# One attention and feed-forward block: the start of the loads, the order of the ScalarE copies, the place of the FFN weight loads and sums, the V banks, and the last layer-norm moments are changed

## The diff under test

- The first half of the first ctx chunk stays on SyncE's queue and the second half goes onto ScalarE's queue, ahead of its small loads; the first two chunks of x go onto ScalarE's queue too.
- TensorE turns the identity matrix into a free bank, 10 times before the turn of Wk and 6 times after it.
- ScalarE copies the turned second chunk of x (wave 3) before it takes the root of the second group of variances, no longer behind it.
- The three loads of the FFN weights (1 MB each) are issued after the first load of maxima, no longer among the stores of waves 0 to 2.
- The sums of absolute values of these weights are taken in six halves within steps 1 to 3, not in three pieces before step 0; TensorE adds the halves.
- The V projections exchange their two pairs of banks (even chunks in banks 2 and 3, odd ones in 4 and 5), the first exponentials wait for three V chunks, and the maxima's unit in bank 5 moves from unit 0 to unit 2.
- The moments of the last four tiles' layer norm go from VectorE to GpSimd; VectorE's and GpSimd's later steps on them come one or two bodies later.

```diff
 K_EXP = R_TERMS + 3
-MAX_BANKS = (5, 0, 1, 0, 1, 5, 0, 1)
+MAX_BANKS = (0, 1, 5, 0, 1, 5, 0, 1)
...
 LOADS = 9
+WARM_TURNS = (10, 6)
+SUM_STEPS = ((1, 1), (1, 6), (2, 1), (2, 6), (3, 1), (3, 4))
...
         wd_nat = sb("wd_nat", [P, EH, I])
-        w_sum = sb("w_sum", [P, 3])
+        w_sum = sb("w_sum", [P, 2, 3])
+        last_tmp = sb("last_tmp", [P, 3, TILES - EARLY])
...
-            return pairs[2 if n % 2 == 0 else 1]
+            return pairs[1 if n % 2 == 0 else 2]
...
             eng.dma_start(w_nat[:, n, :, :], w_nat_src(w)).then_inc(w_loaded[n], 16)
+        def load_half_c(eng, half):
+            at = slice(half * CT // 2, (half + 1) * CT // 2)
+            eng.dma_start(c_in[:, 0, at, :], c_tiles[:, at, :]).then_inc(c_loaded[0], 16)
...
             load_w(sp, W_K, Wk)
-            load_c(0)
-            load_x(sp, 0)
+            load_half_c(sp, 0)
             load_c(1)
-            load_x(sp, 1)
...
             store_parts(0)
-            load_ffn(sp, 0)
...
             store_parts(1)
-            load_ffn(sp, 1)
...
             load_k_stack(At(1))
-            load_ffn(sp, 2)
...
             load_max(At(0))
+            for n in range(3):
+                load_ffn(sp, n)
...
                 pool.tensor_tensor(rows, rows, bo_row[:, :].unsqueeze(1).to_broadcast([P, 2, E]), ALU.add).then_inc(bo_added, 1)
+            def last_moments():
+                a, b, c = (last_tmp[:, row, :] for row in range(3))
+                at = slice(EARLY, TILES)
+                pool.wait_ge(bn_ready, B)
+                steps.did(pool.tensor_tensor(a, bn_all[:, at, 1], bn_all[:, at, 4], ALU.add))
+                steps.did(pool.tensor_tensor(b, bn_all[:, at, 1], bn_all[:, at, 4], ALU.subtract))
+                steps.did(pool.tensor_tensor(c, bn_all[:, at, 2], bn_all[:, at, 5], ALU.add))
+                steps.settle()
+                steps.did(pool.tensor_scalar(ln[:, MEAN, at], a, 0.5, 0.0, ALU.mult, ALU.add))
+                steps.did(pool.tensor_scalar(c, c, 1.0 / E, LN_EPS, ALU.mult, ALU.add))
+                steps.did(pool.tensor_tensor(b, b, b, ALU.mult))
+                steps.settle()
+                steps.did(pool.tensor_scalar(b, b, 0.25, 0.0, ALU.mult, ALU.add))
+                steps.settle()
+                pool.tensor_tensor(ln[:, VAR, at], c, b, ALU.add).then_inc(ve_c_ready, 1)
...
                     x_integers(t + XQ_SLOTS)
-                if t == 1:
+                if t == 2:
...
                 if t == 3:
+                    last_moments()
+                if t == 4:
...
         def _(act):
+            load_half_c(act, 1)
+            load_x(act, 0)
...
                 act.dma_start(bq_col[:, :], bq.rearrange("(h p) -> p h", p=P)).then_inc(small_loaded, 16)
+            load_x(act, 1)
...
             high(1)
+            out_of_turn(3)
             deviation(1)
-            out_of_turn(3)
...
                     act.wait_ge(ffn_loaded, 48)
-                    act.wait_ge(kq_done, 2 * TURNS)
...
                     act.wait_ge(abs_summed, n)
-                w = (wgu_nat[:, 0, :, :], wgu_nat[:, 1, :, :], wd_nat[:, :, :])[n]
-                act.activation(abs_junk, w.rearrange("p a e -> p (a e)"), ACT.Abs, accum_out=w_sum[:, n:n + 1]).then_inc(abs_summed, 1)
+                w = (wgu_nat[:, 0, :, :], wgu_nat[:, 1, :, :], wd_nat[:, :, :])[n // 2].rearrange("p a e -> p (a e)")
+                act.activation(abs_junk[:, 0:I], w[:, n % 2 * I:(n % 2 + 1) * I], ACT.Abs,
+                               accum_out=w_sum[:, n % 2, n // 2:n // 2 + 1]).then_inc(abs_summed, 1)
...
                     exps(At(s), u)
+                    if (s, u) in SUM_STEPS:
+                        abs_sum(SUM_STEPS.index((s, u)))
...
-            for n in range(3):
-                abs_sum(n)
...
                 if m == "k":
-                    pe.wait_ge(c_loaded[n], 16)
+                    pe.wait_ge(c_loaded[n], 32 if n == 0 else 16)
...
+            def keep_warm(count):
+                for _ in range(count):
+                    pe.transpose(bank(6)[:, 0:P], identf[:, :], identf[:, :])
+            keep_warm(WARM_TURNS[0])
             turn_weight(W_K, 4)
+            keep_warm(WARM_TURNS[1])
...
                     exp_unit(s, u)
+                    if n == 0 and u == MAX_BANKS.index(5):
+                        pe.wait_ge(v_stored, CHUNKS)
...
                     if u == 6 and n == 3:
-                        pe.wait_ge(abs_summed, 3)
+                        pe.wait_ge(abs_summed, 6)
                         pe.wait_ge(x2_ready, 1)
-                        pe.matmul(bank(7)[:, 0:3], ones[:, :], w_sum[:, :], start=True, stop=True).then_inc(sums_spread, 1)
+                        pe.matmul(bank(7)[:, 0:3], ones[:, :], w_sum[:, 0, :], start=True, stop=False)
+                        pe.matmul(bank(7)[:, 0:3], ones[:, :], w_sum[:, 1, :], start=False, stop=True).then_inc(sums_spread, 1)
...
                         turn_max(At(0))
-            pe.wait_ge(v_stored, CHUNKS)
+            pe.wait_ge(v_stored, CHUNKS - 1)
...
             statistics(At(B - 1))
-            body(At(3))
-            dve.wait_ge(bn_ready, B)
-            moments(slice(EARLY, TILES))
+            for t in (3, 4):
+                body(At(t))
             furthest(At(B - 1))
-            body(At(4))
-            body(At(5))
+            for t in (5, 6):
+                body(At(t))
             x_scales(slice(EARLY, TILES), 2)
+            body(At(7))
             h_scales(slice(EARLY, TILES))
-            with dve.Fori(0, (TILES - 8) // 2) as i:
+            with dve.Fori(0, (TILES - 10) // 2) as i:
...
                 for c in range(2):
-                    body(At(6 + c, i, 2))
-            steps.leave((TILES - 8) // 2)
+                    body(At(8 + c, i, 2))
+            steps.leave((TILES - 10) // 2)
```

## What the kernel has to compute

```python
def bitlinear(x, w):
    return act_quant(x) @ weight_quant(w).T      # rows to 8-bit integers, weights to -1, 0, 1 by mean(abs(w))
def xattn(q, k, v, mask):
    qh, kh, vh = (heads(a @ W.T + b) for a, W, b in ((q, Wq, bq), (k, Wk, bk), (v, Wv, bv)))
    attn = softmax(where(valid, qh @ kh.T * 16 ** -0.5, -inf))
    return merge(attn @ vh) @ Wo.T + bo
x = x + xattn(layernorm(x), ctx, ctx, mask)
y = layernorm(x)
x = x + bitlinear(square(relu(bitlinear(y, Wg))) * bitlinear(y, Wu), Wd)
```

## Where the time went without the edit

| what | value |
|---|---|
| time, median of 3 runs | 292.23 us |
| the profiled execution | 292.16 us |
| its span | 290.2 us |
| PE (TensorE) busy | 243.9 us (84%) |
| DVE (VectorE) busy | 216.5 us (75%) |
| ACT (ScalarE) busy | 182.2 us (63%) |
| POOL (GpSimd) busy | 120.5 us (42%) |
| moved by DMA | 30.15 MB |

### One profiled run, no edit

One profiled execution on the slowest core, in us unless ns is written; L12 is line 12 of the kernel. 1 busy time (PEld: TensorE's weight loads), 2 busy tenths in 40 slices (PEclk: granted clock), 3 DMA queues, 4 the chain that ended last, 5 costly groups with the idle time before them and its releaser, 6 DMA issues.

```text
span 290.2 us, 5872 instructions
## 1 busy us (share of the span) xinstructions
PE 243.9 (84%) x1881; PEld 151.2 (52%) x1890; DVE 216.5 (75%) x426; ACT 182.2 (63%) x293; POOL 120.5 (42%) x201
## 2 busy tenths in 40 slices
PE   1896999499799999999999999988877584888853
PEld 0553455277455676657666666645444342544432
DVE  0469985477868889796978788765459997899992
ACT  2172953650266766666786867686599583788850
POOL 9211243332021314584764412256326852666431
PEclk9999999979989999999999999999999997999999
DMA  5976999997014524444253524000000010011101
GB/s 159 358 243 200 271 281 297 239 227 233 0 50 113 111 65 115 106 114 111 82 115 80 109 64 111 1 3 2 2 0 18 21 37 18 19 36 36 36 27 45
DMA packets 44808, 30.15 MB, mean 104 GB/s; under 512 B 3936, under 2 KB 44528, under 8 KB 44784
## 3 DMA queue, kind: packets, MB, share of 16 engines
q1 hardware_dynamic: 44224, 29.84, 38.6%
q10 hardware_dynamic: 560, 0.01, 0.1%
HBM read 21.31 MB, written 8.39 MB: 102 GB/s over the span
## 4 chain that ended last, share of the span: by engine, by line
PE 45%; DVE 18%; issue 13%; ACT 6%; DMA 6%; POOL 5%; SPq 4%; DVEq 1%; POOLq 0%; ACTq 0%
PE banks L852 9%; PE banks L865 8%; PE banks L829 7%; PE banks L796 5%; PE banks L1006 4%; DVE q_stack L1273 4%; PE banks L902 4%; DMA q_parts<-split 3%; SPq L349 2%; POOL xn L552 2%; DMA c_in<-in_ctx 2%; DVE neg_max L1152 2%; PE banks L878 2%; PE banks L784 2%; ACT split L661 1%
## 5 line engine op out<-in xcount | busy, mean ns | idle before, releaser
L661 ACT ACTIVATE split<-banks 128x512 f32<-128x512 f32 x128 | 72.9, 594 | 46.8 <-PE banks L852 46.0
L1152 DVE TENSOR_REDUCE neg_max<-banks 128x2 f32<-128x512 f32 x128 | 84.6, 686 | 19.7 <-PE banks L829 18.5
L829 PE MATMUL banks<-k_stack,q_stack 97*128 97x256 bf16 x256 | 50.2, 278 | 4.7 <-DVE neg_max L1152 4.5
L852 PE MATMUL banks<-q_stack,k_stack 99*128 99x256 bf16 x256 | 50.0, 279 | 4.5 <-DVE v_all L1122 1.9
L965 PE MATMUL banks<-c_tr,c_in 128*128 128x512 bf16 x119 | 32.1, 390 | 16.7 <-DVE q_stack L1273 9.5
L865 PE MATMUL banks<-split,xn 128*32 128x256 f32 x512 | 34.3, 385 | 0.7 <-ACT split L661 0.7
L852 PEld LDWEIGHTS banks<-q_stack,k_stack 99*128 99x128 bf16 x256 | 20.2, 99 | 25.2 <-ACT split L661 13.1
L552 POOL TENSOR_SCALAR xn<-k_stack 128x1024 bf16<-128x1024 f32 x16 | 16.8, 1048 | 36.4 <-ACT k_stack L724 36.4
L829 PEld LDWEIGHTS banks<-k_stack,q_stack 97*128 97x128 bf16 x256 | 25.1, 100 | 11.8 <-DVE neg_max L1152 5.5
L444 POOL TENSOR_SCALAR split<-rest 128x512 bf16<-128x512 f32 x16 | 11.9, 749 | 36.2 <-DVE rest L1110 36.0
L965 PEld LDWEIGHTS banks<-c_tr,c_in 128*128 128x128 bf16 x128 | 10.3, 100 | 29.6 <-DVE q_stack L1273 12.2
(11 more groups left out here) (123 smaller groups left out, 413.3 us busy)
## 6 DMA issues: line engine op xcount, KB each, us to landing
k_parts<-split SPq DMA_DIRECT2D x8, 384.0 KB, 3.9
k_stack<-k_parts SPq DMA_DIRECT2D x16, 192.0 KB
k_stack<-k_parts SPq DMA_DIRECT2D x48, 64.0 KB
q_parts<-split SPq DMA_DIRECT2D x8, 384.0 KB, 5.6
q_stack<-q_parts SPq DMA_DIRECT2D x16, 192.0 KB
q_stack<-q_parts SPq DMA_DIRECT2D x48, 64.0 KB
c_in<-in_ctx SPq DMA_DIRECT2D x4, 512.0 KB, 8.7
x_all<-in_x SPq DMA_DIRECT2D x4, 512.0 KB, 9.3
```

The source lines that it names most:

```text
L661: act.activation(probs[:, u, :], bank(2 + u % 2), ACT.Exp, scale=SCALE).then_inc(exp_done, 1)
L829: ins = pe.matmul(bank(max_bank(s, u))[:, k * S:(k + 1) * S], q_stack[0:K_MAX, slot, h, qt * P:(qt + 1) * P], k_stack[0:K_MAX, slot, h, :] ...
L852: ins = pe.matmul(bank(2 + u % 2)[:, k * S:(k + 1) * S], k_stack[0:K_EXP, slot, h, kt * P:(kt + 1) * P], q_stack[0:K_EXP, slot, h, :], sta ...
L1152: dve.tensor_reduce(neg_max[:, s.mod(2), u // 4, 2 * (u % 4):2 * (u % 4) + 2], bank(max_bank(s, u)).rearrange("p (k n) -> p k n", k=2), AX ...
```

## Forecast, written ahead of the run

Up to about 60 us engines waiting on one another and a nearly full DMA queue bound it, then TensorE, and VectorE in the bodies. Savings of 2 + 1 + 5 + 1 + 2 + 1 - 1 = 11 us gave 281.2 us, within 276.5 to 287.

## Timing with the edit

Change in run time: -3.1%.

The changed kernel took 282.79 us, the median of 10 runs (280.55 to 283.78), and the kernel before 293.07 us in runs taken at the same time. The ratio is 0.969 with a 95% interval of 0.9644 to 0.9736: 9.1 us less (7.7 to 10.4).

A forecast was written before the change was run, and what follows sets the result against it.

The forecast's parts named there:

- The largest term, the store queue: Last wave: ScalarE's 5.6 us wait for a slot goes, as the store lands in time without 3 MB of weights; 5 us.
- 1 us more for the clock: Stretch from 57 us: the idle stretch went before a low clock of 0.72; 1 us back.
- The prediction's 11 us for the transfer of 3 MB: Store queue: 3 MB of FFN weights were put at some 11 us of transfer at the rates of the rows.
- The bodies: Feed-forward bodies from 230 us, VectorE busy 11.06 us of 12: seven small operations fewer there give 1 us.
- The start: First projections and first chunk: a running TensorE and earlier landing save time, but VectorE's first normalisation waits for x; 2 us.
- The copy ahead of the root: Wave 3: TensorE's wait of 2.9 us for the copy goes, but VectorE is nearly full there; 1 us.
- The V banks: TensorE's wait of 1.9 us for V goes, and part of the 0.79 clock behind it; 2 us.
- The half sums: Six half sums enter ScalarE's steps, where it has gaps; 1 us against the change.
- The prediction's way to the other side: Steps: maxima and first half sum wait behind the weights, holding TensorE, and VectorE eats the projections' gain; 296 us, slower 0.05.

## Looking back

### Why the prediction was right, and which of its terms were wrong

The forecast was 281.2 us, within 276.5 to 287, and 282.79 us was measured. The direction and the size were right, but the terms were off in opposite ways and made up for each other, so the close number is in part luck.

**What made the kernel faster.** No single part gives the 9.1 us: five parts of the change each shortened a stretch, by 0.4 to 4 us, and the largest of them by the traces is the FFN weights' leaving the store queue. The means of the few profiles with a part's old code against those with its new code give: the FFN weights 4.0 us, the last four tiles' layer norm moved off VectorE and spread over later bodies 2.8 us, the V banks 2.1 us, the start of the loads 1.7 us, ScalarE's earlier copy 0.4 us, and 0.6 us lost by the half sums. That is 10.4 us, against 9.1 us (7.7 to 10.4) by the time. The times of single parts put another one first, and of the two parts that were tried alone only this one was clear of the scatter: the layer norm alone on the kernel before took 6.1 us off (3.9 to 8.3; 285.34 us against 291.65); put back alone in the changed kernel, it cost 3.0 us by the ratios (285.02 us) and lengthened the stretch from the first body to the tenth from 42.1 to 45.3 us. The FFN weights alone took off 0.4 us, and cost 2.1 us when put back. Both parts stand by their traces; which of them is the larger is not settled.

**The largest term, the store queue: over-sized, and the step that failed.** The prediction gave 5 us for ScalarE's wait of 5.6 us, in the last of the eight waves, for a slot whose store lay behind 3 MB of FFN weights, and 1 us more for the clock. With the weights and their sums moved alone the wait was gone, yet the kernel took 290.36 us against 291.68 us (ratio 0.9985, 0.9934 to 1.0036); with the weights alone put back, the changed kernel took 283.86 us, 2.1 us more by the ratios. Two things were read wrongly. The 5.6 us are one execution's: with this part of the code unchanged, another profile had a wait of 3.0 us, and with the weights put back in the changed kernel it was 3.85 us. And a wait taken away is not the path shortened by as much: without it ScalarE waited 1.0 us for TensorE at the same place. From TensorE's turn of the value weights to ScalarE's high part of the last wave the three profiles with the weights in the queue took 7.5, 4.9 and 5.7 us, and the five without them 2.9 us, so the weights cost 4.6, 2.0 and 2.9 us there; the 0.8 us in the stretch behind it make 4.0 us in the mean, where 6 us were counted. Why still less reached the time is not shown. In the one profile with the weights alone moved, 1.5 us stood against it in a later start and 2.2 us in the steps (133.4 us instead of 131.2), where the granted clock was 0.57 in the first 8 us. The prediction's 11 us for the transfer of 3 MB do not come out of the trace before either: at the 218 GB/s of its stretch from 57 us they are some 14 us. The sum does not use them.

**The bodies: under-sized.** The prediction counted seven small operations of VectorE as 1 us. In the trace before, they took from 227.29 to 229.22 us, 1.9 us, and half of this is the sixth of them, which alone took 0.92 us. It began while GpSimd rounded 1024 columns and ended with it. VectorE and GpSimd in the trace before (start us, us, engine, line):

```profile
227.98 1.04 POOL L552 TENSOR_SCALAR xn<-k_stack 128x1024 bf16<-128x1024 f32 x1 [0.26 <-ACT k_stack L724]
228.11 0.92 DVE L1076 SCALAR_TENSOR_TENSOR ln<-ln 128x4 f32<-128x4 f32 x1
229.06 0.16 DVE L1078 TENSOR_TENSOR ln<-ln 128x4 f32<-128x4 f32 x1
```

The last of the seven, with as few elements, took 0.16 us. The Trainium skill, in "SBUF — State Buffer", section "Who interferes with whom", says that VectorE and GpSimd share a pair of ports that one of them holds for a whole instruction, and that a VectorE operation with two SBUF inputs contends with a GpSimd one that reads SBUF. This trace agrees: the operation has two such inputs and ends at 229.03 us, and GpSimd's ends at 229.02. Not every overlap costs, though: the last of the seven has two such inputs as well and was not held by GpSimd's operation over 128x1, on record from 229.00 to 229.28 us. The products of bodies 3 and 5 were 10.3 us apart in all three profiles with the seven operations on VectorE and 8.0 us in all five without, so this part is worth 2.3 us. The rest came from the order. All fifteen small operations of the scales stood in one gap before body 6, and TensorE was without work for 4.4 us there; split over two gaps, its longest wait was 3.05 us. Its timeline before, and then after the change:

```profile
243.43 1.49 PE L965 MATMUL banks<-c_tr,c_in 128*128 128x512 bf16 x3 [4.42 <-DVE q_stack L1273]
```

```profile
234.17 1.04 PE L1000 MATMUL banks<-c_tr,c_in 128*128 128x512 bf16 x4 [3.05 <-DVE q_stack L1308]
```

Behind the longer wait three matmuls took 1.49 us, behind the shorter one four took 1.04. This part does not come every time. With the scales in two gaps TensorE waited 2.9 to 3.05 us in all five profiles; in three of them it came back at its full pace, and in two, with the V banks put back and with the layer norm alone, its four matmuls took 1.89 us and VectorE's chain behind them 2 us more. So the products of bodies 5 and 8 were 15.7 to 15.9 us apart in the three and 17.7 to 17.9 us in the two, against 16.8 to 17.5 us with the old order. Over the stretch from the first body to the tenth the new order saved between 1.2 and 4.1 us, 2.8 us between the means, where 1 us was counted.

**The start: about right, for another reason.** The prediction counted 2 us for an earlier first chunk and a TensorE that already runs, and held that VectorE's first normalisation waited for x. Before, it did not: the second group of x was there at 12.39 us, but ScalarE took the root only at 16.68 us, behind its copies of TensorE's turned chunks, and VectorE waited 2.1 us for it. After, x was there at 13.18 us and the root came as soon as the variance did, at 15.67 us. Over the profiles the first normalisation was at 18.2, 19.7 and 19.0 us with the old start and at 17.1 to 17.5 us with the new one and the turns of the identity matrix, 1.7 us between the means. These turns did halve the first four projections (3.75 to 1.96 us), but without them the changed kernel took 281.01 us against 282.79: nothing is lost by the time. Its first normalisation was at 18.0 us, as its x was there 0.8 us later. With the first chunk landing early, x is what is waited for; the new order of the loads was not tried without the rest.

**The copy ahead of the root: over-sized.** 1 us was counted for TensorE's wait of 2.9 us for ScalarE's copy of the second chunk of x. From ScalarE's first normalisation to TensorE's turn of the value weights the three profiles with the old order took 27.92 us. With the new order three took 26.86 us, the 1 us that was counted, but two took 28.55 us, so it is 0.4 us in the mean. The wait had moved rather than gone: ScalarE now waited 1.0 us for VectorE before the next normalisations, and the copy behind them kept TensorE waiting for up to 2.2 us. In the two slower profiles the eight projections behind that wait took 5.40 us, in the others 3.70. The lines are from the changed kernel with the V banks put back, and with the FFN weights put back:

```profile
31.84 5.40 PE L822 MATMUL banks<-c_tr,w_tr 128*128 128x512 f32 x8 [2.15 <-ACT c_tr L618]
```

```profile
32.23 3.70 PE L823 MATMUL banks<-c_tr,w_tr 128*128 128x512 f32 x8 [2.16 <-ACT c_tr L619]
```

It wasn't tried alone, so this is a reading of traces.

**The V banks: right.** 2 us was counted. The stretch from ScalarE's high part of the last wave to its first exponential took 24.2 and 24.2 us before and with the layer norm alone, 23.4 and 23.4 us with the weights moved and the old banks, 22.1 us with the new banks and the old place of the weights, and 21.3 us three times with both: the banks are worth 2.1 us there and the weights 0.8 us, whatever the other does. With the banks put back alone the kernel took 283.5 us, 1.3 us more by the ratios. The clock that was to come back with it did (0.79 to 1.00), but the steps did not get shorter by it.

**The half sums: about right.** 1 us was counted against the change. The sixteen steps took 131.2 us before and 131.8 us after, 0.6 us more. The prediction's way to the other side, in which the loads of maxima and the first half sum wait behind the 3 MB and hold TensorE for several microseconds, didn't come about: the 3 MB were issued from 61.96 us on, ScalarE did its first half sum at 75.68 us straight after an exponential, and from 60 to 120 us TensorE's matmuls waited 0.6 us in all for a load of maxima.

**What stays open.** The layer norm alone saved 6.1 us in the time, and its stretch explains 1.2 to 4.1 of them; the interval's near end, 3.9 us, would fit. The shares of the layer norm (3.0 us), of the weights (2.1 us), of the V banks (1.3 us) and of the turns (none) by putting them back come from ratios whose intervals overlap with that of the whole change, so their order is not shown by the times. The loads of the start and ScalarE's earlier copy were never tried alone. Low clocks come and go between profiles: in the first 45 us four of the eight have a slice at 7 or 8 tenths, the fourth, the fifth or both of the fifth and sixth, and the others none. What decides whether TensorE comes back from a wait of 2 to 3 us at its full pace or at half of it is open too; it is worth 1.7 us in the waves and 2 us in the bodies.

### What to carry to other kernels

A wait in one profile may be that one execution's: look at the same stretch of other runs before the whole of it goes into a sum, and subtract what the engine would have waited for next at the same place (1.0 us of the 5.6 here). Cut all traces at the same few instructions, as a stretch that takes one of two lengths in unchanged code otherwise passes for an effect. Small operations on a saturated engine are worth what they hold up and not what they are busy: gather the gap from one large operation to the next, with the waits between, and spread such work over several bodies. Where engines share a stage, price the chain behind the gap as well: behind waits of 4.4 to 4.5 us TensorE soon ran at half its pace in all three profiles that had them, and behind waits of about 3 us in some only.

### What the runs showed of the hardware

- An operation of VectorE over 128x4 elements took 0.9 to 1.0 us instead of 0.16 to 0.20 when it began 0.06 to 0.20 us behind an operation of GpSimd of 1.04 to 1.08 us, and ended with it. After the change it hit another one, a tensor_scalar, which ended at 231.73 us with GpSimd's at 231.70 us. The Trainium skill, in "SBUF — State Buffer", section "Who interferes with whom", names tensor_scalar among the operations that can take the shared ports, where their operands meet certain conditions, and this trace agrees:

```profile
230.66 1.04 POOL L573 TENSOR_SCALAR xn<-k_stack 128x1024 bf16<-128x1024 f32 x1 [0.39 <-ACT k_stack L752]
...
230.72 1.01 DVE L1097 TENSOR_SCALAR ln<-ln 128x4 f32<-128x4 f32 x1
```

- TensorE fell to 1.2 GHz for 3.5 us behind a wait of 1.9 us that followed full work, and not at once: with the V banks put back, the units of score matmuls started 0.22 us apart right after the wait and 0.43 us apart from 1.9 us after its end on, and the granted clock was 0.79 in the 8 us from 72 us. The Trainium skill, in "TensorE: Matmul & The Clock Gate", section "What's actually happening", has these two levels, 1.2 GHz by default and after idling and 2.4 GHz when busy; the trace agrees, with spacings in the ratio of two.

- The same wait did not always have the same price. Behind 2.15 us TensorE took 5.40 us for eight projections in two profiles, and behind 2.16 us 3.70 us in another; behind 3.02 us it took 1.89 us for four matmuls of a body in one profile, and 1.04 us in two others.
